# A two-layer graph kernel: the padding entries of the gather lists point to 128 rows of zeros in place of one

**Trace summary.** How to read it: one execution, slowest core, us unless ns; L and a number is a source line. 1 busy time by engine, 2 the same in 40 slices (tenths; PEclk the granted TensorE clock), 3 DMA queues, 4 the chain that set the end, 5 groups by cost and what they waited for, 6 DMA issues and landing times.

```text
span 722.9 us, 6451 instructions
## 1 busy us (share of the span) xinstructions
PE 179.6 (25%) x1430; PEld 149.2 (21%) x1430; DVE 494.0 (68%) x1698; ACT 250.5 (35%) x403; POOL 480.0 (66%) x479
## 2 busy tenths in 40 slices
PE   0415569753352343000000467006000000000000
PEld 0314356542241343000000457006000000000000
DVE  8898988988996569838622872973840488076488
ACT  2568947443243352000000351122000098036085
POOL 7300177778777777637777716887777777777773
PEclk9957585655555566555555679657655555555555
DMA  8979969999999999985567235111239558946255
GB/s 322 362 254 375 378 240 385 363 261 218 220 225 278 364 381 185 64 153 195 199 72 112 71 104 172 26 37 45 53 53 42 68 168 155 103 121 199 53 195 164
DMA packets 40729, 134.40 MB, mean 186 GB/s; under 512 B 9147, under 2 KB 21568, under 8 KB 36464
## 3 DMA queue, kind: packets, MB, share of 16 engines
q1 hardware_dynamic: 20442, 96.31, 34.8%
q0 software_dynamic: 14688, 30.29, 31.2%
q10 hardware_dynamic: 5564, 7.44, 2.8%
HBM read 101.73 MB, written 32.28 MB: 185 GB/s over the span
## 4 chain that ended last, share of the span: by engine, by line
DVE 30%; POOL 27%; DMA 20%; issue 14%; ACT 6%; PE 2%; ACTq 1%; DVEq 1%; SPq 0%; POOLq 0%; PEldq 0%
POOL gathered L379 26%; DMA arena<-in_adj_t 12%; DVE running L774 6%; DVE K L818 4%; DMA gathered<-h_rows,idx 4%; DMA running<-running 3%; DVE diag L728 2%; DVE Q L927 1%; ACT running L450 1%; PE ps L578 1%; ACT arena L426 1%; ACT arena L466 1%; DVE L_rest L929 1%; DVE st L1085 1%; DVE qv L847 1%
## 5 line engine op out<-in xcount | busy, mean ns | idle before, releaser
L379 POOL DMA_INDIRECT gathered<-h_rows,idx x396 | 394.0, 995 | 191.6 <-issue 118.8
L578 PE MATMUL ps<-diag,arena 128*128 128x128 f16 x1024 | 108.4, 293 | 137.2 <-ACT arena L426 61.8
L578 PEld LDWEIGHTS ps<-diag,arena 128*128 128x128 f16 x1024 | 95.3, 137 | 155.0 <-DVE K L818 78.0
L818 DVE MAX8 K<-ps 128x8 f32<-128x256 f32 x248 | 100.6, 420 | 30.7 <-PE ps L578 29.5
L426 ACT ACTIVATE arena<-arena 128x4096 f16<-128x4096 int32 x22 | 79.5, 3612 | 93.8 <-DMA arena<-in_adj_t 74.7
L774 DVE SCALAR_TENSOR_TENSOR running<-running,cont,gathered 128x128 f32<-128x128 f32 x217 | 75.0, 345 | 46.4 <-DMA gathered<-h_rows,idx 30.1
L393 POOL DMA_INDIRECT arena<-running,eidx x63 | 61.4, 975 | 31.0 <-issue 18.9
L540 ACT ACTIVATE arena<-gathered,arena 128x128 f32<-128x128 f32 x176 | 66.5, 400 | 19.4 <-DVEq L1209 15.8
L774 DVE SCALAR_TENSOR_TENSOR running<-running,cont,arena 128x128 f32<-128x128 f32 x173 | 61.1, 353 | 10.3 <-ACT arena L540 4.6
L497 ACT ACTIVATE sd<-mv,epsb 128x4 f32<-128x4 f32 x8 | 2.4, 297 | 137.6 <-DVEq L1090 137.6
L1176 DVE COPY qv<-gathered 128x8 f32<-128x8 f32 (+1 forms) x23 | 3.8, 199 | 67.7 <-DMA gathered<-h_rows,idx 67.4
(11 more groups left out here) (218 smaller groups left out, 442.8 us busy)
## 6 DMA issues: line engine op xcount, KB each, us to landing
arena<-in_adj_t SPq DMA_DIRECT2D x32, 2048.0 KB, 14.9
running<-running SPq DMA_DIRECT2D x38, 512.0 KB, 3.0
gathered<-h_rows,idx POOLq DMA_INDIRECT x396, 6.6
running<-running ACTq DMA_DIRECT2D x10, 512.0 KB, 21.6
h_rows<-arena SPq DMA_DIRECT2D x8, 260.0 KB, 3.2
h_rows<-running ACTq DMA_DIRECT2D x1, 2048.0 KB, 7.7
arena<-in_adj SPq DMA_DIRECT2D x1, 2048.0 KB, 10.1
out<-arena SPq DMA_DIRECT2D x8, 256.0 KB, 2.2
```

The source lines that it names most:

```text
L379: gp.indirect_dma_start(G[:, slot(n) * CH + e, 0:wide], None, src, bass.IndirectOffsetOnAxis(ap=idx[g][:, c * CH + e:c * CH + e + 1], axis=0),
L578: last = nc.tensor.matmul(ps[0][:, bank, at:at + P], mask[s][:, col:col + P], diag[:, c, :], start=c < 2, stop=c >= 2)
L818: ins = v.max(K[:, t % 2, s * M8:(s + 1) * M8], ps[0][:, s // 2, s % 2 * 2 * P:(s % 2 + 1) * 2 * P])
```

**Old kernel.**

- device time, median of 3 runs: 732.12 us (729.36 to 733.81)
- the profiled execution's own time: 724.72 us
- its span in the trace: 722.9 us
- granted TensorE clock, mean: 0.604
- VectorE busy: 494.0 us (68%)
- GpSimd busy: 480.0 us (66%)
- ScalarE busy: 250.5 us (35%)
- TensorE matmul busy: 179.6 us (25%)
- DMA, the gathers' queue (q0): share of 16 engines: 31.2% for 30.29 MB
- DMA, the loads' and stores' queue (q1): share: 34.8% for 96.31 MB
- chain that ended last: DVE 30%, POOL 27%, DMA 20%, issue 14%, ACT 6%

**Task.**

```python
# N = 4096 nodes, 128 features; adj is sparse: the probability of an edge falls with both node numbers
h = jnp.maximum(_layernorm(x, axis=-1), 0.0)
x = x + L0(h, adj)          # L0: for each node the maximum of h over its neighbours, 0 without any
h = jnp.maximum(_layernorm(x, axis=-1), 0.0)
x = x + L1(h, W, a, adj)    # L1: graph attention over the same neighbours

# L1
h = input @ W
e = leaky_relu((h @ a_src)[:, None] + (h @ a_dst)[None, :], negative_slope=0.2)
valid = (adj > 0) & (h.sum(axis=1) != 0)[None, :]
att = jnp.where(valid, softmax(jnp.where(valid, e, -1e9), axis=1), 0.0)
attention = jnp.where(att >= 1e-4, att, 0.0) * valid.sum(axis=1)[:, None]
attention = jnp.where((att.max(axis=1) > 1e-4)[:, None], attention, 0.0)
return elu(h + attention @ h)
```

**Modification.** Before, every padding entry has the index N, and `t0` and `t1` have one row of zeros behind their 4096 rows. After, both have 128 such rows, and a padding entry of lane p has the index N + p. The index is made by the larger of the entry's bits and `pad` (N + p where the entry is padding, 0 elsewhere), in place of an addition of 2 N and a limit of N, so one operation on VectorE less per group; one `iota` on GpSimd is new, and the tile of zeros covers 128 partitions.

```diff
-    t0 = nc.dram_tensor("h0_rows", [N + 1, F], f32, kind="Internal").ap()
-    t1 = nc.dram_tensor("h_rows", [N + 1, ROW], f32, kind="Internal").ap()
+    t0 = nc.dram_tensor("h0_rows", [N + P, F], f32, kind="Internal").ap()
+    t1 = nc.dram_tensor("h_rows", [N + P, ROW], f32, kind="Internal").ap()
...
-        zrow = sb("zrow", [1, ROW])
+        zrow = sb("zrow", [P, ROW])
+        padrow = sb("padrow", [P, 1])
...
-            sp.dma_start(t0[N:N + 1, :], zrow[:, 0:F]).then_inc(pad_rows_in, 16)
-            sp.dma_start(t1[N:N + 1, :], zrow[:, :]).then_inc(pad_rows_in, 16)
+            sp.dma_start(t0[N:N + P, :], zrow[:, 0:F]).then_inc(pad_rows_in, 16)
+            sp.dma_start(t1[N:N + P, :], zrow[:, :]).then_inc(pad_rows_in, 16)
...
-                sp.dma_start(run[g][P * CAP[g]:P * CAP[g] + 1, :], zrow[:, 0:F]).then_inc(zrow_in, 16)
+                sp.dma_start(run[g][P * CAP[g]:P * CAP[g] + 1, :], zrow[0:1, 0:F]).then_inc(zrow_in, 16)
...
+            step(gp.iota(padrow[:, :], [[0, 1]], base=N, channel_multiplier=1, allow_small_or_imprecise_dtypes=True))
             step(gp.memset(zrow[:, :], 0.0))
...
-                inc(v.tensor_scalar(pad[:, 0:cap], q_, float(M8), float(2 * N), ALU.is_lt, ALU.mult))
+                inc(v.tensor_scalar(pad[:, 0:cap], q_, float(M8), padrow[:, 0:1], ALU.is_lt, ALU.mult))
...
-                done(v.tensor_tensor(idx[g][:, :], idx[g][:, :], pad[:, 0:cap], ALU.add))
-                done(v.tensor_scalar(idx[g][:, :], idx[g][:, :], N, None, ALU.min))
+                done(v.tensor_tensor(idx[g][:, :], idx[g][:, :], pad[:, 0:cap], ALU.max))
```

**Forecast.** The prediction took GpSimd's issue of row gathers, one each 1.25 us, as the bound. Its terms 11 + 3 + 1 = 15 us off 732 gave a forecast of 717 us, 709 to 727 in 8 of 10 cases.

**Effect.** New time over old: 0.9738, so faster.

| | before | after |
|---|---|---|
| device time, median | 731.96 us (729.36 to 733.81, 4 runs) | 712.42 us (712.06 to 713.44, 4 runs) |
| span of the profiled execution | 722.9 us | 710.3 us |
| GpSimd busy | 480.0 us | 481.3 us |
| VectorE busy | 494.0 us | 494.2 us |
| gathers' queue (q0), share of 16 DMA engines | 31.2% | 16.3% |

The ratio is 0.9738, with a 95% interval of 0.9706 to 0.9769: 19.5 us less.

What follows compares the result with a forecast made beforehand.

Steps and rivals of the forecast that it cites:

- What bounds the kernel: Around the change: GpSimd issues one row gather each 1.25 us whatever its rows hold; the change takes no gather away.
- One shared row is served slowly: Ends of gather lists: four gathers of nearly all pads landed 1.55 us each; with 128 rows pads cost what real rows cost.
- The wait for the store, 11 us: First layer, 200 to 325 us: GpSimd's 11 us of slack, its 12.1 us wait for a running-rows store, given back.
- The other half of the step: First layer, 200 to 325 us: stores and adjacency loads, held up by pads, should come in time; 11 us in all.
- The last chunk of the first layer, 3 us: End of first layer: VectorE waits 10.7 us, mostly hidden by GpSimd's fetches of ends; 3 us gained, an estimate.
- The second layer, 1 us: Second layer, 500 to 560 us: GpSimd issues back to back, late landings are hidden; only 1 us at the last group.
- The way to no gain: First layer: late VectorE search sets the wait, loads don't use freed DMA, first gather 2 us later: 734 us; within 1% 0.15.

**Why the prediction was right.**

The forecast was 717 us, from 709 to 727; the kernel took 712.4 us, from 732.0. The mechanism was right, and one term of its sum was too small.

**The main cause.** In the first layer GpSimd, which issues the row gathers one behind the other, stood still between the second and the third group, because the running rows of the first group, whose ends it was to fetch, were stored late: GpSimd waited 12.09 us for that store in the trace of before, and 21.01 us in an execution of the changed kernel with the shared row put back. With all padding on one row the gathers' queue took 31.2% of the 16 DMA engines for 30.29 MB; with 128 rows it takes 16.3% for the same packets and bytes. The store ran on the same engines: it let GpSimd go on 29 and 35 us after its issue in those two executions. With 128 rows that wait is gone. Two runs show that this is most of it: with the shared row kept and only the fetch of the ends moved behind the last gathers, so that the late store is not met, the kernel took 716.5 us where before took 735.7, which is 19.1 of the 22.8 us that spreading the first layer's padding gave in the same set of runs (what the move is worth with the padding spread was not run); with the shared row put back and all else of the change kept, it took 734.7.

The store was late for two reasons, and the change moved both. The search, whose adjacency loads landed in 14.9 us in the median before and 12.5 after, came to that store at 287.59 us before and at 265.49 after. And the store took 29 us, where after no store of running rows took more than 14.0. As an estimate from these numbers, either part alone would have ended the wait of the first trace: 265.49 + 29.2 is 294.7, and 287.59 + 14.0 is 301.6, both ahead of the 304.85 at which GpSimd began to wait (316.94 less 12.09). No run takes the two apart.

**What bounds the kernel: right.** The step said that GpSimd's issue leads to the end, one gather each 1.25 us whatever its rows hold. GpSimd's busy time is 480.0 us before and 481.3 us after, and a gather's mean is 995 and 996 ns. What the change gives elsewhere bears this out by coming to nothing: the search of the first layer ends 22 us earlier (its last store is issued at 265.49 us, after 287.59), and only GpSimd's wait of it is gained.

**One shared row is served slowly: right.** The step expected padding to cost what real rows cost once it is spread. Four gathers of little but padding landed in 6.2 us before and land in 5.1 us after, which is the pace of their issue. The run with the shared row put back (734.7 us) shows that it is the address and not the index arithmetic or the wider rows of zeros. In the end of the search the DMA engines were 0.96 busy for 96 GB/s with the shared row, and 0.26 for 79 GB/s without.

A store that SyncE issues and GpSimd's gathers hold up fits the Trainium skill, "DMA: Bandwidth & Descriptors", section "Issuing engines are not separate DMA queues": DMAs started by any engine run on the same 16 DMA engines and interleave there. The trace's number beside it is the store's 29 us in the stretch of 0.96.

**The wait for the store, 11 us: too small.** This is the term that was off. The step took GpSimd's slack beside its issues from 200 to 325 us, 11 us, for the wait, which itself measured 12.1, both from one execution of 724.72 us, while the timed runs were at 729.36 to 733.81. That gap was not followed up; it probably lay in the same wait. In the execution of 735.13 us with the shared row put back, the wait was 21.01 us, 8.9 us more, of 10.4 us more span, and with the shared row in the first layer alone it was 20.8 us. The other half of the step, that the stores and the adjacency loads would come in time, held: the loads landed in 12.5 us in the median, after 14.9, and the store was issued 22 us earlier. How long GpSimd waits for that store differs between executions and between sets of runs (the kernel before took 722.3, 732.0 and 735.7 us in three sets), while with the first layer's padding spread, over 4 or 128 rows, it took 712.0 to 712.9 us in the same three sets. So the size of the gain hangs on the kernel before, about 10 to 23 us, and that a forecast of 15 came near the 19.5 of this set is in part luck. Why the shared row costs more in one set than in another is open.

**The last chunk of the first layer, 3 us: about right.** The step said that its rows land late and that other work hides most of it. VectorE's wait for them went from 10.74 to 7.18 us, and GpSimd's wait for the rows that the second layer gathers, which are made behind it, from 17.48 us (18.03 with the shared row put back) to 15.38 us: 2.1 to 2.7 us.

**The second layer, 1 us: nothing.** The step counted 1 us at the last group. From the second layer's first gather to the end it takes 286.3 us before (722.9 less 436.60) and 286.6 us after (710.3 less 423.71). With the shared row left in the second layer alone the kernel took 712.9 us, and with it in the first layer alone 737.1 us, no faster than before. The late landings there were hidden, as forecast: the DMA share of one stretch fell from 0.47 to 0.22 with 49 instructions of GpSimd in it both times.

**The way to no gain: did not come.** It said that the search alone sets when the store is done, that the loads have no use for the freed DMA, and that a wait for the wider stores of zeros delays the first gather by 2 us. The search did set when the store was issued, but the loads did use the freed DMA, as above, and the first gather came 0.28 us later (86.20 to 86.48).

**The sum.** In the traces, 11.8 us of the wait for the store (12.09 to 0.30) and 2.1 us of the wait ahead of the second layer make 13.9 us, and the first gather of the second layer came 12.9 us earlier (436.60 to 423.71); of the missing 1.0 us, 0.28 is GpSimd's later first gather, and the rest was not followed. With a wait of 21 us in place of 12 the same sum gives 22 to 23 us, and the span with the shared row put back is 23.0 us above that of after (733.3 to 710.3).

**What to carry to other kernels.**

Padding entries of a gather should not all point at one row: give them a few rows, and compare with more; here four did what 128 did. Look for the cost not in the gather itself, whose landings may be hidden, but in what shares the DMA engines with it, here a store that another engine waits for. And when the profiled execution is faster than every timed run, a wait may be longer in those, as one probably was here: size a term from it as a lower bound.

**What the runs showed of the hardware that was not expected.**

A gather of 128 rows of 520 bytes that nearly all read one address was 1.5 to 1.7 us in landing (6.2 us for four, 13.4 us for eight between 549.11 and 562.56 us), against the 1.25 us of its issue. That is not much more by itself, yet it filled the queue so far that single gathers landed up to 64.6 us after their issue, and 12.8 us without the shared row. With each address read up to 32 times in a gather, nothing of it was left: the gathers' queue was at 15.9%, as with 128 addresses (16.3%).

The cost of the shared row was not the same in all sets of runs: the kernel before took 722.3 us on one chip and 735.7 us on another, while with the first layer's padding spread (over four rows on the one, over 128 on the other) it took 712.0 and 712.9 us there. Whether the chip or something else makes that difference is not shown.
